# Tile forms of the projections and the place of a reduction in a four-stage transformer kernel

### What does this kernel compute?

```
def _L0_attn_ref(...):            # 16 heads, latent size 32, rotary, causal softmax
    ...
    return y @ cproj_w.T + cproj_b             # output projection

def _L0_ffn_ref(x, w_gate, w_up, w_down):      # widths 256 and 704
    def fp4_quant_dequant(x):                  # blocks of 16
        scale = maximum(max(abs(xb)) / 6.0, 1e-12)
        return grid[searchsorted(mid, abs(xb / scale))] * sign(xb) * scale
    h = silu(fp4_linear(x, w_gate)) * fp4_linear(x, w_up)
    return fp4_linear(h, w_down)               # 704 -> 256

def _L1_attn_ref(tokens, ...):
    x = rms_norm(tokens)
    def step(state, x_t):                      # 16 heads, state size 64, 512 steps
        state = tanh(state @ tanh(a) + x_t @ b)
        return state, state @ c + skip * x_t
    return tokens + outs @ w_out.T + b_out     # output projection
```

### What does the change do?

In attention the output projection, and the first of two key projections of a sequence, are cut into four products of 32 output rows each. In the feed-forward stage the 64 unused rows of the last chunk of h and of the down weights are set to zero once, and that product runs over 128 rows; the block maxima of a later x are taken before the rounding instead of after it. In the recurrence the projection is cut into 64x64 tiles: two halves of the tokens and two halves of the contraction, the latter in two PSUM banks that VectorE adds one after the other. The transposes of xn move from bank 0 to bank 1.

```diff
                 def out_projection(bank, half):
                     for n in range(2):
                         q = 2 * half + n
                         for c in range(CC):
-                            out = nc.tensor.matmul(bank[:, n * DIM:(n + 1) * DIM], yfT[:, c, q * P:(q + 1) * P], wc_t[:, c, :],
-                                                   start=(c == 0), stop=(c == CC - 1))
+                            for t in range(GROUP):
+                                out = nc.tensor.matmul(bank[rows_of(t), n * DIM:(n + 1) * DIM], yfT[:, c, q * P + t * LATENT:q * P + (t + 1) * LATENT],
+                                                       wc_t[:, c, :], start=(c == 0), stop=(c == CC - 1), skip_group_check=True)
                     out.then_inc(proj_full, 1)
+                def project_keys(bank):
+                    for c in range(CC):
+                        for t in range(GROUP):
+                            at = DIM + t * LATENT
+                            out = nc.tensor.matmul(bank[rows_of(t), :], w_qk16[:, c, at:at + LATENT], xT[:, c, :],
+                                                   start=(c == 0), stop=(c == CC - 1), skip_group_check=True)
+                    out.then_inc(k16_full, 1)
...
-                        project(near[1], DIM, 0, k16_full)
+                        project_keys(near[1])
...
+                nc.vector.memset(w_downT[FFN % P:P, KD - 1, :], 0.0)
+                nc.vector.memset(hT[FFN % P:P, :, KD - 1, :], 0.0).then_inc(set_up, 1)
...
+                    if exists(i, 3):
+                        dve.wait_ge(x_loaded[(j + 3) % UNROLL], 16 * k + 16 * ((j + 3) // UNROLL + 1))
+                        nc.vector.tensor_reduce(amax[:, n, 0:XB], blocks(x[:, (j + 3) % UNROLL, :]), AX.X, ALU.max,
+                                                apply_absolute_value=True).then_inc(x_amax, 1)
                     if rounds(i):
...
-                    if exists(i, 3):
-                        dve.wait_ge(x_loaded[(j + 3) % UNROLL], 16 * k + 16 * ((j + 3) // UNROLL + 1))
-                        nc.vector.tensor_reduce(amax[:, n, 0:XB], blocks(x[:, (j + 3) % UNROLL, :]), AX.X, ALU.max,
-                                                apply_absolute_value=True).then_inc(x_amax, 1)
                     if exists(i, 0):
...
                 def down(j, chunks):
                     for kd in chunks:
-                        m = min(P, FFN - kd * P)
-                        out = nc.tensor.matmul(ps_down[:, 0:DIM], hT[0:m, j % 2, kd, :], w_downT[0:m, kd, :],
+                        out = nc.tensor.matmul(ps_down[:, 0:DIM], hT[:, j % 2, kd, :], w_downT[:, kd, :],
                                                start=(kd == 0), stop=(kd == KD - 1))
...
-    TURN, MIX, OUT = 0, (1, 3), 2
+    TURN, MIX, OUT = 1, (1, 3), (2, 0)
...
-                        nc.vector.tensor_tensor(z[:, s, :], room[:, s, OUT, :], x_twice[:, s, :], ALU.add).then_inc(z_added, 1)
+                        nc.vector.tensor_tensor(z[:, s, :], room[:, s, OUT[0], :], x_twice[:, s, :], ALU.add).then_inc(z_half, 1)
+                        dve.wait_ge(z_half, i)
+                        nc.vector.tensor_tensor(z[:, s, :], room[:, s, OUT[1], :], z[:, s, :], ALU.add).then_inc(z_added, 1)
...
-                    out = nc.tensor.matmul(room[:, s, OUT, :], outs[:, s, c, :], w_outT[:, c, :], start=(c == 0), stop=(c == CC - 1))
+                    for tokens in range(2):
+                        for r in range(2):
+                            out = nc.tensor.matmul(room[half(tokens), s, OUT[r], :], outs[half(r), s, c, half(tokens)], w_outT[half(r), c, :],
+                                                   start=(c == 0), stop=(c == CC - 1), skip_group_check=True)
```

More of the change, by code:

```diff
@@ L1118, in _ @@
                 nc.gpsimd.memset(exponent[:], -0.5).then_inc(set_up, 1)
-                pool.wait_ge(set_up, 1)
+                pool.wait_ge(set_up, 2)
                 def step(i, j, k):
@@ L1240, in _ @@
                 pe.wait_ge(kept.loaded, 16)
+                pe.wait_ge(set_up, 2)
                 def up(j, ps, at):
@@ L1357, in recurrence @@
         twice_half, twice_ready = sem("twice_half"), sem("twice_ready")
-        z_added, mv_ready = sem("z_added"), sem("mv_ready")
+        z_half, z_added, mv_ready = sem("z_half"), sem("z_added"), sem("mv_ready")
         veps_ready, rstd_ready, x3_ready = sem("veps_ready"), sem("rstd_ready"), sem("x3_ready")
@@ L1611, in step @@
                                 if before:
-                                    fill(j, OUT, 40, True)
+                                    fill(j, OUT[0], 40, True)
                                 await_count(xn_ready, next_tile)
@@ L1621, in step @@
                                 if before:
-                                    fill(j, OUT, 9, c == 0)
+                                    fill(j, OUT[0], 9, c == 0)
                                 if c == 0:
```

### What does the profiler show before the change?

How to read it: one execution, slowest core, us unless ns; L and a number is a source line. 1 busy time by engine, 2 the same in 40 slices (tenths; PEclk the granted TensorE clock), 3 DMA queues, 4 the chain that set the end, 5 groups by cost and what they waited for, 6 DMA issues and landing times. The chain is left out here.

```text
span 2405.0 us, 86970 instructions
## 1 busy us (share of the span) xinstructions
PE 2294.1 (95%) x34816; PEld 1559.1 (65%) x34816; DVE 1652.6 (69%) x4605; ACT 1066.8 (44%) x2707; POOL 1236.3 (51%) x1674
## 2 busy tenths in 40 slices
PE   7999999999999999869999999988999999997997
PEld 3566666656666666446666666657777777775775
DVE  3788888888877777458888888872444444443997
ACT  2655556655566666422222222222444444443444
POOL 3555555555555555337777777762443333341333
PEclk8999999999999999989999999997999999998999
DMA  3211111111111111020000000000100010001222
GB/s 98 87 50 63 58 63 63 63 63 63 63 63 63 63 61 56 32 65 27 31 31 31 29 27 31 31 20 24 31 31 31 31 34 31 31 28 46 80 88 78
DMA packets 101618, 117.59 MB, mean 49 GB/s; under 512 B 10672, under 2 KB 80080, under 8 KB 101456
## 3 DMA queue, kind: packets, MB, share of 16 engines
q1 hardware_dynamic: 101456, 115.44, 14.5%
HBM read 48.29 MB, written 33.55 MB: 34 GB/s over the span
## 5 line engine op out<-in xcount | busy, mean ns | idle before, releaser
L1447 ACT ACTIVATE r_state<-ps_state 128x64 f32<-128x64 f32 x1024 | 228.7, 223 | 336.3 <-PE ps_state L1544 330.6
L1541 PE MATMUL ps_state<-r_state,later_pairs_a 64*64 64x32 f32 x8192 | 340.9, 221 | 18.5 <-ACT r_state L1447 12.7
L1541 PEld LDWEIGHTS ps_state<-r_state,later_pairs_a 64*64 64x64 f32 x8192 | 287.7, 135 | 99.8 <-issue 81.4
L1544 PE MATMUL ps_state<-r_state,later_pairs_a 64*64 64x32 f32 x8192 | 341.1, 222 | 0.0
L423 DVE CUSTOM_DVE_ANT_0 ps_near<-ps_near,mask 128x512 f32<-128x512 f32 (+1 forms) x512 | 270.2, 588 | 92.0 <-PE ps_near L519 91.9
L295 POOL TENSOR_SCALAR_AFFINE_SELECT probsT<-probsT 128x512 f32<-128x512 f32 x256 | 159.3, 634 | 278.6 <-ACT probsT L406 169.1
L1544 PEld LDWEIGHTS ps_state<-r_state,later_pairs_a 64*64 64x64 f32 x8192 | 285.1, 135 | 0.0
L423 DVE CUSTOM_DVE_ANT_0 ps_far<-ps_far,mask 128x384 f32<-128x384 f32 (+1 forms) x512 | 198.3, 457 | 31.3 <-PE ps_far L519 30.3
L1254 PE MATMUL ps_down<-kept_w_downT,f_hT 128*128 128x256 f32 (+1 forms) x768 | 190.6, 390 | 1.9 <-ACT f_hT L1166 1.9
L1161 ACT ACTIVATE f_silu<-ps_gate 128x704 f32<-128x704 f32 x64 | 48.5, 757 | 313.8 <-PE ps_gate L1246 310.3
L527 PE MATMUL ps_far<-Q,K 32*128 32x256 f32 (+2 forms) x1536 | 178.7, 414 | 1.0 <-ACT probsT L403 0.5
(11 more groups left out here) (208 smaller groups left out, 5512.5 us busy)
## 6 DMA issues: line engine op xcount, KB each, us to landing
q_swap<-q_sin SPq DMA_DIRECT2D x128, 128.0 KB, 2.1
k_swap<-k_sin SPq DMA_DIRECT2D x128, 128.0 KB, 2.1
xT<-in_xT_dram SPq DMA_DIRECT2D x16, 512.0 KB, 3.7
xtok<-in_x_dram SPq DMA_DIRECT2D x16, 512.0 KB, 3.9
x_rows<-x SPq DMA_DIRECT2D x16, 512.0 KB, 2.9
f_x<-x_rows SPq DMA_DIRECT2D x64, 128.0 KB, 2.0
x_rows<-f_x SPq DMA_DIRECT2D x64, 128.0 KB, 1.7
r_x<-x_rows SPq DMA_DIRECT2D x64, 128.0 KB, 2.0
```

The source lines that it names most:

```text
L1447: nc.scalar.activation(state[:, j % 2, banks, :, t, 0, :], sums[:, j % 2, banks, :, now], ACT.Tanh).then_inc(state_ready[t], 1)
L1541: nc.tensor.matmul(sums[half(v), j % 2, stays, c, now], A[half(v), 3 * q, c, :], last[half(v), stays, c, :], start=False, stop=True, skip_ ...
L1544: out = nc.tensor.matmul(sums[half(1 - v), j % 2, changes, c, now], A[half(v), 3 * q + 1 + was, c, :], last[half(v), changes, c, :], start ...
```

### What were the times without the change?

| | before |
|---|---|
| median of 3 runs | 2406.42 us (2405.65 to 2412.16) |
| profiled execution, its own time | 2406.75 us |
| span in the profile | 2405.0 us |
| TensorE busy | 2294.1 us (95%) |
| VectorE busy | 1652.6 us (69%) |
| ScalarE busy | 1066.8 us (44%) |
| GpSimd busy | 1236.3 us (51%) |

### Faster or slower?

The edit saved 2.8% of the run time.

| | before | after |
|---|---|---|
| median | 2406.03 us (2404.79 to 2412.16, 4 runs) | 2340.5 us (2337.42 to 2341.68, 4 runs) |
| span in the profile | 2405.0 us | 2335.7 us |

The ratio is 0.9721, 95% interval 0.9702 to 0.974: 65.5 us faster.

What follows compares the result with a forecast made beforehand. The prediction took a VectorE and GpSimd ring to hold the feed-forward stage, and TensorE and ScalarE to alternate in the recurrence. 21 + 23 + 5 = 49 us; 2406 - 49 = 2357 us, range 2333 to 2392.

Steps and rivals of the forecast that it cites:

- 21 us for the feed-forward stage: Feed-forward stage: maxima moved into the 1.06 us wait for GpSimd shorten each tile by 0.33 us, over 64 tiles.
- 23 us for the recurrence: Recurrence: if the four 64x64 tiles stream together, drains go, saving 0.18 us of 0.63 us per projection, 128 times.
- 5 us for attention: Attention: output projections and one key projection per batch lose one of two form changes, 0.1 us each, 48 times.
- The rival that tiles stream two at a time: Recurrence: each projection grows about 0.4 us, 51 us over 128, against 26 us won elsewhere: 2431 us; slower had chance 0.07.
- by itself next to nothing: Feed-forward stage: filling the last chunk to 128 rows alone brings next to nothing, since TensorE isn't the limit.
- The second addition on VectorE: Recurrence: the added VectorE addition falls in idle time before the next feed; no cost was put on it.

### Why was the prediction right, and which term was too small?

The main cause of the 65.5 us is in the recurrence: its two projections per tile now run in 64x64 tiles like the step products around them (the products of the state, one group per time step), so TensorE no longer changes its tile form on both sides of each. That stage went from 576.2 to 535.7 us, 40.5 us.

The prediction forecast 49 us in three terms, 21 us for the feed-forward stage, 23 us for the recurrence and 5 us for attention. The direction and all three mechanisms held, and the term of the recurrence was too small.

- **Recurrence: forecast 23 us, came 40.5 us.** The prediction put 0.18 us of gain on each of 128 projections. A step with a projection went from 1.23 to 0.90 us, 0.33 us. The prediction looked only at the 0.63 us from a projection's start to the next step product, which became 0.46 us: 0.17 us, as estimated, though the 0.18 us had not been worked out from any row, so that its closeness is in part luck. (What it called two products of 256 columns in that stretch are the two records of one float32 product.) It left out what lies outside that stretch: the 0.16 us between the last step product and the projection became 0.04 us, and the step products behind it run from first to last start in 0.39 us where they took 0.44 us. 0.17 + 0.12 + 0.05 = 0.34 us. With this part of the change alone the recurrence took 536.0 us and the kernel 2368.38 us against 2403.59 us. That the form is the cause, and not the cutting, two measurements show. With the projection cut into two 128x64 products the recurrence kept 573.2 us. And 16 columns in the 128x128 form, added behind each projection of the changed kernel, cost 0.49 us each and brought it back to 2404.55 us, while 16 columns in the 64x64 form cost 0.12 us. The Trainium skill has a rule that fits (TensorEngine Tiling (Array Packing), Key Properties): changing the tiling mode, and not just the tile, drains TensorE. The traces agree that the change has a price, 0.33 to 0.37 us for the way out and back; how much of it is draining they don't show.
- **The rival that tiles stream two at a time: did not happen.** It had the 64x64 projection grow by 0.4 us. The next step product starts 0.46 us behind the first of its eight records, where it started 0.63 us behind the first of two records in 128x128. Nor does the 64x64 projection stream clearly faster: in attention before the change four 128x128 products of the same 256 columns, one behind the other, took 1.93 us up to the start of the next product, 0.48 us each.
- **Feed-forward: forecast 21 us, came 21.7 us.** The prediction's mechanism was a ring, in which VectorE rounds and forms h and its scales, GpSimd multiplies by the reciprocals, and the next rounding waits for GpSimd. Moved into that wait, the maxima of a later x no longer lengthen the round: GpSimd's product for h comes every 8.56 us in place of 8.86 us. With the maxima moved alone the stage lost 17.5 us.
- **Zero rows: "by itself next to nothing" held.** These rows fill the last chunk of the down product from 64 to 128 rows. With them alone the kernel took 2406.5 us against 2403.59 us, and TensorE's waits for GpSimd grew. What the prediction didn't say is that they are worth something once the ring is shorter: without them TensorE then needs 8.59 us per tile against 8.54 us of the ring, and the stage is 4.2 us longer. That is why the two parts together give the 21.7 us and the maxima alone 17.5 us.
- **The second addition on VectorE: free, as forecast.** The prediction put it into idle time. It takes 0.42 us per tile, and with it the recurrence still lost 40.5 us, about the 42 us that the steps with a projection account for.
- **Attention: forecast 5 us, about right, by two errors that offset each other.** The prediction put 0.1 us on each of 48 projections that share the form of the product ahead of them. In the trace 23 output projections and ten key projections won twice that, 0.19 to 0.20 us, four key projections 0.10 us, and six output projections behind a 128x128 product became 0.13 to 0.14 us longer; added up this is an estimate of 6 us. The stage itself went from 1035.0 to 1028.0 us, but its length varies by 11.7 us with the granted clock among kernels in which it is the same, so these 7.0 us prove little, and this part wasn't tried alone.

### What carries over to other kernels?

Where short products alternate with inserts from other work, look at the form column of TensorE's timeline: an insert in another form pays on both sides, here 0.33 us for a projection that the next product follows after 0.46 us once the forms agree, and giving it the neighbours' form wins that even when nothing streams faster. Look at both neighbours of every place where the insert stands: in attention the cut that won 0.20 us between most products cost 0.14 us where the product ahead was in 128x128. Count the price from the last product before the insert to the last of the group behind it, not from the insert's start. And when two limits lie close together, moving one brings the other forward. So try each part alone, and don't drop one for giving nothing there: the zero rows gave nothing alone and 4.2 us together with the moved maxima.

### What did the runs show of the hardware?

A product of 16 columns, in one 64x64 tile among others of the same form, cost 0.12 us of a recurrence step, although the next step product started only 0.01 us later; the group of step products behind it stretched from 0.39 to 0.48 us. In the 128x128 form it cost 0.49 us. Here the number of columns said little about what a small product costs between others. The weights of the step product behind a 128x128 projection were loaded from 0.01 us before that product, those behind a 64x64 projection from 0.11 us before it. The length of the attention stage differed by up to 11.7 us between executions of kernels that are the same up to there (1032.1 us at a mean granted clock of 0.99, 1043.8 us at 0.97), more than the change in that stage is worth.
